# Vision tower on one core: order of the embedding's first loads, its weights in three transfers, small tables issued by the sync queue

### What does this kernel compute?

```python
def _L0_tok_ref(x, W, b, cls_token, pos_embedding):
    patches = x.reshape(Bc, C, nh, PH, nw, PW)
    patches = patches.transpose(0, 2, 4, 1, 3, 5).reshape(Bc, nh * nw, PATCH_DIM)   # 64 x 36 x 768
    tokens = jnp.einsum('bnp,dp->bnd', patches, W) + b                               # W is 256 x 768
    cls = jnp.broadcast_to(cls_token, (Bc, 1, D))
    tokens = jnp.concatenate([cls, tokens], axis=1)
    return tokens + pos_embedding
...
h = _L0_tok_ref(x, L0_tok_W, L0_tok_b, L0_tok_cls_token, L0_tok_pos_embedding)
h = h + _L0_attn_ref(_layernorm(h, axis=-1), ...)
h = h + _L0_ffn_ref(_layernorm(h, axis=-1), ...)    # top-1 of 8 experts
h = h + _L1_attn_ref(_layernorm(h, axis=-1), ...)   # Mamba-2, gate, norm
h = h + _L1_ffn_ref(_layernorm(h, axis=-1), ...)    # top-2 of 8 experts
```

### What was edited?

The sync queue requests the patches of tile 0 first, then `wT` in three transfers of two chunks each (256 KB) with a semaphore for each, then `base`, `pos` and `ident`, then the patches of tiles 1 and on. In tile 0, TensorE waits for each third of `wT` just ahead of its chunks; it waits for `loaded` (now 48, three transfers) only before the first transpose. The 20 transfers of `weights` and `small` are issued by the sync queue after the patches of the last tile and no longer by ScalarE's queue at tile 8.

```diff
+        WPARTS = 3
+        wT_in = [sem(f"wT_in{j}", c) for j in range(WPARTS)]
+        span = KP // WPARTS
...
         def _(sp):
-            sp.dma_start(wT[:, :, :], a["tok_WT"].rearrange("(c p) d -> p c d", p=128)).then_inc(loaded, 16)
-            sp.dma_start(base[0:TT, :], a["cls_or_b"]).then_inc(loaded, 16)
-            sp.dma_start(pos[0:TT, :], a["pos"]).then_inc(loaded, 16)
-            sp.dma_start(ident[:, :], a["ident"]).then_inc(loaded, 16)
+            rows = a["tok_WT"].rearrange("(c p) d -> p c d", p=128)
 
             def load(i, k):
                 reused(sp, embedded, i, NP)
                 sp.dma_start(patches[:, k, :, :], a["patchesT"][:, i, :, :]).then_inc(patches_in[k], 16)
+                if isinstance(i, int) and i == 0:
+                    for j in range(WPARTS):
+                        at = slice(j * span, (j + 1) * span)
+                        sp.dma_start(wT[:, at, :], rows[:, at, :]).then_inc(wT_in[j], 16)
+                    sp.dma_start(base[0:TT, :], a["cls_or_b"]).then_inc(loaded, 16)
+                    sp.dma_start(pos[0:TT, :], a["pos"]).then_inc(loaded, 16)
+                    sp.dma_start(ident[:, :], a["ident"]).then_inc(loaded, 16)
             run(sp, NT, NP, [(0, load)])
+            weights.issue(sp)
+            small.issue(sp)
 
         @block.tensor
         def _(pe):
-            pe.wait_ge(loaded, 64)
-
             def project(i, k):
                 pe.wait_ge(patches_in[k], (i - k) * (16 // NP) + 16)
                 reused(pe, h_done, i, 2)
                 for kc in range(KP):
+                    if isinstance(i, int) and i == 0 and kc % span == 0:
+                        pe.wait_ge(wT_in[kc // span], 16)
                     mm = nc.tensor.matmul(psE[0:TT, k % 2, 0:D], patches[:, k, kc, :], wT[:, kc, :],
                                           start=kc == 0, stop=kc == KP - 1)
                 mm.then_inc(embedded, 1)
-            run(pe, NT, NP, [(0, project), (3, lambda i, k: ln.turn(pe, i, k))])
+            def turn(i, k):
+                if isinstance(i, int) and i == 0:
+                    pe.wait_ge(loaded, 48)
+                ln.turn(pe, i, k)
+            run(pe, NT, NP, [(0, project), (3, turn)])
...
-            dve.wait_ge(loaded, 64)
+            dve.wait_ge(loaded, 48)
...
                     raw.issue(act, i // 2, i // 2 + 1)
-                if isinstance(i, int) and i == 2 * len(Split.NAMES):
-                    weights.issue(act)
-                    small.issue(act)
```

### Where does the old version spend its time?

The page is one execution under the profiler, slowest core; times in us unless marked ns, Lnnn a source line. Parts: engine busy times, 40 slices in busy tenths (PEclk is TensorE's granted clock), DMA queues, the critical chain, the costliest instruction groups (busy, mean ns, idle before and its releaser), DMA issues. The chain is left out here.

```text
span 1662.0 us, 32615 instructions
## 1 busy us (share of the span) xinstructions
PE 1362.2 (82%) x10510; PEld 1219.4 (73%) x10510; DVE 1009.8 (61%) x1804; ACT 850.1 (51%) x1776; POOL 437.2 (26%) x516
## 2 busy tenths in 40 slices
PE   7789999999985298899367998988772699999991
PEld 5578888888864298898356776766562599999991
DVE  3535666655676444545656889989657355555555
ACT  0234444444431075676356766666341477777770
POOL 1310000000005122221323566656420122222224
PEclk9899999999995598999568989998986799999995
DMA  7300000000003276671200000000010544534416
GB/s 234 99 1 2 2 1 2 1 0 0 0 1 116 85 241 213 231 258 43 63 0 1 1 1 1 0 0 0 1 46 16 184 159 158 172 138 156 158 48 182
DMA packets 63058, 125.24 MB, mean 75 GB/s; under 512 B 19196, under 2 KB 46105, under 8 KB 55048
## 3 DMA queue, kind: packets, MB, share of 16 engines
q1 hardware_dynamic: 51376, 100.76, 18.6%
q0 software_dynamic: 6720, 18.36, 3.5%
q10 hardware_dynamic: 4888, 5.20, 0.9%
HBM read 189.47 MB, written 16.60 MB: 124 GB/s over the span
## 5 line engine op out<-in xcount | busy, mean ns | idle before, releaser
L1801 PE MATMUL ffn_ps<-ffn_xbT,ffn_w 128*128 128x128 f32 x2240 | 272.5, 282 | 23.9 <-DMA ffn_bias<-in_b 23.8
L1801 PEld LDWEIGHTS ffn_ps<-ffn_xbT,ffn_w 128*128 128x128 f32 x2240 | 265.4, 198 | 27.0 <-issue 26.9
L1867 DVE TENSOR_TENSOR ffn_hid_low<-ffn_hid,ffn_hid_high 128x1024 fp32r<-128x1024 f32 x70 | 85.8, 1225 | 233.1 <-ACT ffn_hid_high L1843 233.1
L1837 ACT ACTIVATE ffn_hid<-ffn_ps,ffn_bias 128x128 f32<-128x128 f32 x560 | 159.7, 369 | 120.9 <-PE ffn_ps L1801 120.8
L1872 DVE TENSOR_TENSOR ffn_w_low<-ffn_w,ffn_w_high 128x2048 fp32r<-128x2048 f32 x70 | 160.5, 2292 | 39.1 <-ACT ffn_w_high L1849 39.1
L1814 PE MATMUL ffn_ps<-ffn_w_high,ffn_hid_high 128*128 128x256 f32 x560 | 167.1, 298 | 12.6 <-issue 6.7
L1710 POOL DMA_INDIRECT ffn_y_rows<-ffn_yb,ffn_target x70 | 69.2, 989 | 373.4 <-DVE ffn_yb L1861 373.4
L1814 PE MATMUL ffn_ps<-ffn_w_low,ffn_hid_high 128*128 128x256 f32 x560 | 161.0, 288 | 0.0
L1814 PE MATMUL ffn_ps<-ffn_w_high,ffn_hid_low 128*128 128x256 f32 x560 | 161.0, 288 | 0.0
L1397 DVE SCALAR_TENSOR_TENSOR m_acc<-m_raw,conv_w,m_acc 128x111 f32<-128x111 f32 x396 | 151.1, 450 | 12.5 <-ACT m_acc L1326 11.0
L1849 ACT ACTIVATE ffn_w_high<-ffn_w 128x2048 fp32r<-128x2048 f32 x70 | 133.0, 1900 | 1.1 <-DMA ffn_w<-in_W 1.1
(11 more groups left out here) (253 smaller groups left out, 3365.6 us busy)
## 6 DMA issues: line engine op xcount, KB each, us to landing
ffn_w<-in_W SPq DMA_DIRECT2D x140, 1024.0 KB
ffn_bias<-in_b SPq DMA_DIRECT2D x70, 128.0 KB
patches<-in_patchesT SPq DMA_DIRECT2D x22, 333.0 KB
ffn_yg<-ffn_y_rows SPq DMA_DIRECT2D x21, 288.0 KB, 5.1
ffn_x_rows<-xr SPq DMA_DIRECT2D x22, 111.0 KB
ffn_x_rows<-ln_xn SPq DMA_DIRECT2D x22, 111.0 KB
out<-h SPq DMA_DIRECT2D x7, 288.0 KB
ffn_xb<-ffn_x_rows,ffn_source POOLq DMA_INDIRECT x70, 3.7
```

The source lines that it names most:

```text
L1801: mm = nc.tensor.matmul(ps1[:, (s * NU + u) % 4, q * BLOCK:(q + 1) * BLOCK], w1[:, s, kc, f * 128:(f + 1) * 128], xbT[:, s, kc, :], start= ...
L1837: ins = nc.scalar.activation(hid[:, f, :], ps1[:, (s * NU + u) % 4, q * BLOCK:(q + 1) * BLOCK], ACT.Silu, bias=bias1[:, s, f:f + 1])
L1867: nc.vector.tensor_tensor(hidl[:, k % 2, :, :], hid[:, :, :], hidh[:, k % 2, :, :].bitcast(F32), ALU.subtract).then_inc(hid_low, 1)
```

### How fast was the old version?

| what | value |
|---|---|
| time, median of 3 runs | 1666.54 us (1662.55 to 1676.63) |
| the profiled execution's own time | 1663.82 us |
| its span in the profile | 1662.0 us |
| mean granted TensorE clock | 0.894 of full speed |
| busy: PE, DVE, ACT | 1362.2, 1009.8, 850.1 us |
| 36.0 to 47.2 us | PE busy 11.15 of 11.20 us, granted clock 1.00 |
| 47.2 to 56.0 us | PE busy 0.00 of 8.80 us, granted clock 0.71 |
| 56.0 to 61.6 us | PE busy 5.55 of 5.60 us, granted clock 0.54 |
| 61.6 to 92.0 us | PE busy 26.92 of 30.40 us, granted clock 1.00 |
| first 120 us, sync queue / ScalarE's queue | 8.58 MB / 5.20 MB |

### What was expected?

TensorE was taken to set the embedding's pace, the rest of the stage following it. Savings of 11.2 + 3.5 us less a 1 us charge gave 13.7 us off 1666.5, so about 1653 us, range 1645 to 1661.

### Did it help?

The edit saved 1.2% of the run time.

The kernel with the change took 1649.48 us (median of 4 runs, 1645.00 to 1652.79) and the kernel before 1667.62 us (median of 4, 1662.55 to 1676.63) on the same chip: a ratio of 0.9884, with a 95% interval of 0.9834 to 0.9933. That is 18.1 us less, with an interval of some 11 to 28 us.

The account below looks back on a forecast made before the run.

Parts of the forecast that it names:

- the gap and the slow tile behind it: Embedding's middle, around ScalarE's 20 issues at tile 8: TensorE's 8.90 us idle and 2.3 us of half-clock tile vanish, 11.2 us.
- The start, forecast at 3.5 us: Embedding's start: first matmul, at 11.82 us, needs only first patches and a third of the weights; 3.5 us saved, within 2 to 5.
- The charge of 1 us for the sync engine at the block's end: End of the embedding's block: sync engine, after 16.6 us of issues, arrives at 78.3 us, others at 77.4 us; costs 1 us.
- The way to a slower kernel that was named: Embedding block's end: sync engine's issues take some 33 us, it arrives at about 95 us instead of 92; time about 1669 us.
- Nothing later changes: Stages after the embedding: no change in time, since the tables are wanted long after.

### Why was the prediction right, and where its terms were off?

**The main cause of the shorter time: ScalarE's queue is rid of a burst of 20 issues.** Before, ScalarE issued 20 table transfers in a row at tile 8, 16.25 us in which it copied no transposed tile; TensorE, with two PSUM buffers for its transposes, stood still for 8.90 us. With only the tables moved to the sync queue the kernel took 1651.4 us beside 1666.5, a ratio of 0.991 (0.9875 to 0.9945), and with only the start changed 1665.2 us, 0.9988 (0.9964 to 1.0011). The whole change, in the same rounds, took 1650.8 us, 0.9909. The tables are all of the gain that can be told in the whole time; the gain of the start is seen only at the end of its stage.

**The forecast that the gap and the slow tile behind it, 8.9 + 2.3 = 11.2 us, vanish in full was right.** In the kernel with only the tables moved the way from the end of the fourth tile to the attention fell from 69.96 to 58.31 us, by 11.6 us. Nothing refilled it. That it is a matter of ScalarE's queue time in one burst, and not of the traffic of small transfers, was shown by leaving all 20 on ScalarE and spreading them over twelve tiles: 0.8 us of TensorE's wait for ScalarE was left, and the attention began at 84.3 instead of 94.8 us. The Trainium skill states in "DMA: Bandwidth & Descriptors", section "Issuing engines are not separate DMA queues", that the transfers run on the same 16 DMA engines whichever engine starts them and that the choice saves only issue time on the sequencer. As to the issue time these runs agree: it was what the move took from ScalarE, 16.25 us without a copy that TensorE needed.

**The start, forecast at 3.5 us, was worth 2.9 us on the mean; the size was about right, and the path was not.** The forecast lowered the gain because transfers requested behind the first third of the weights share the DMA engines with it, which would hold the first matmul back. The first matmul moved by the whole 7.1 us, from 11.82 to 4.75 us. What took part of the gain back was the next tile, which the forecast did not look at: its patches arrive at 12.0 to 12.5 us, hardly later than the first matmul of before, and TensorE waits 2.0 to 3.0 us for them. In one trace the fourth tile was done 4.6 us earlier than before, in the next 2.9 us. Over four traces with the early loads and three without, the means differ by 2.9 us, but single traces by 1.4 to 4.6 us, so that the forecast of 3.5, within 2 to 5, came out near is in part luck.

Sharing between requests is the smaller part of that tile's lateness: with the patches of tiles 2 and 3 requested only after those of tile 1 had landed, tile 1 started 1.0 us sooner, and tile 2 then waited 2.1 us. The larger part is that three of the 16 parts of its transfer come last: with those two tiles held back 13 parts had landed by 7.9 us and the last at 11.1 us. It was so in the kernel before, where 13 parts of tile 0 had landed by 7.4 us and the last at 11.7 us, just ahead of the first matmul. The small operands `base` and `pos`, requested ahead of the late tile, are a likely reason; no run moved them, and it stays open.

The clock behind the wait differed too. After 3.0 us of waiting the granted clock was 0.50 and the next three tiles took 9.47 us; after 2.04 us in another execution of the same kernel it was 1.00 and they took 8.02 us. In the trace's record of the clock it rose at 8.7 us, before the wait, and fell at 12.1 us in the first of these two, and rose at 10.6 us, within the wait, in the second, whose first tile had therefore run slowly throughout (5.43 us against 4.73). The forecast had no term for the wait of the second tile nor for the slow first matmuls. The Trainium skill's page "TensorE: Matmul & The Clock Gate", section "What's actually happening", says that the throttled state is the default and that activity releases it, and that the gate's measuring runs free of the kernel's start. With the first the traces agree: TensorE's first matmuls are slow wherever they stand, 7 records from 12.5 to 14.5 us and 10 from 16.5 to 18.5 us in the kernel before, 6 from 7 to 9 us and 11 from 14.5 to 16.5 us in the changed one. With the second, one kernel at 1.00 and at 0.50 in the same place is compatible; no run here shows it.

**The charge of 1 us for the sync engine at the block's end was wrong; it is 0.** The forecast let the sync engine reach the block's end 0.9 us late. The step that failed took over the 16.6 us that the 20 issues had needed on ScalarE's queue. On the sync queue they took 12.95 us (60.38 to 73.33), and ScalarE's last copy ends at 75.81 us, so the sync engine is 2.5 us early. The way to a slower kernel that was named, a sync engine late at the block's end, is real but was not met: with 18 tables issued a second time and waited for, 7.9 us of issues and 2.4 us of landing more, the attention began at 88.3 us instead of 78.6 to 80.4.

**"Nothing later changes" holds for the work and not for its time.** The embedding became 16.2 us shorter in the first pair of traces and the whole execution 13.2 us. In the changed kernel the last part of the attention ran at a granted clock of 0.83 instead of 1.00, and the attention took 487.8 instead of 483.3 us; what follows it took 1.5 us less. Four of eight traces have the slow attention, all four with the early start, but one with the early start has not, so the cause is not shown. Nor is it needed to explain why the whole change measured no faster than the tables alone: what follows the attention took from 1076.9 to 1092.5 us in the eight traces, and a gain of 3 us at the start is less than the intervals of some 6 us either way that the two ratios have.

The sum was 11.2 + 3.5 - 1 = 13.7 us and 1653 us. The stage gave 11.6 + 4.6 = 16.2 us in the first trace of the whole change and 11.5 + 2.9 = 14.4 us in the second, and the medians give 18.1 and 15.7 us. The time, 1649.5 us, lies within the range of 1645 to 1661 us. The largest term was right by its mechanism. That the total came within 3.5 us is in part luck, since the charge and the path of the start were off and the later stages scatter by more than either. Whether the gain is over or under 1% the runs do not settle: the ratios are 0.9884 and 0.9909, and both intervals hold 0.99.

### What carries over to other kernels?

Issues on a compute engine's queue stand in front of its own work: ScalarE began no copy for 16.25 us while it issued 20 transfers. Look in the timeline for such runs of issues, and compare their length with what the buffers behind that engine bridge, here 7.8 to 8.1 us. A burst can go to a queue with slack, or be spread out one or two at a time, and the two were worth nearly the same here, 11.6 and 10.4 us; if it goes to the sync queue, count when that engine reaches the end of the block. An earlier first matmul is worth only as much as the second tile's data allow, so forecast when these land, to the last of their 16 parts. A change of a few microseconds is better read at the end of its stage than in a total that scatters by more.

### What did the runs show of the hardware?

The time of an issue depended on when it was issued, more than on its size. The two transfers of `rw` (256 and 8 KB) took 2.28 us behind the patches and `less_e`, and 0.89 us when issued again 11 us later; `less_e`, of 3.5 KB, took 1.81 us and then 0.34 us; all 18 small tables took 12.3 and then 7.9 us. The 1 MB of the matrix `Wo_raw` took 0.40 us to issue on ScalarE's queue in the kernel before, and 4.12 us with the tables spread, when the DMA engines were busy 0.98 of the time (30 to 44 us). What makes an issue wait was not tried.

Of the 16 parts in which a transfer of patches lands, three came last in every trace: the sixteenth 4.3 us behind the thirteenth for tile 0 of the kernel before (11.69 and 7.42 us), 2.7 us for tile 1 of the changed kernel (12.19 and 9.52 us). With no other patches requested behind tile 1, the 16 DMA engines were busy 0.20 of the time from 7.5 to 10 us.

In the first microseconds the granted clock stands at 1.00 in the windows although TensorE's matmuls come more slowly than later: in the kernel before 7 records from 12.5 to 14.5 us and 10 from 16.5 to 18.5 us, while the trace's first record of the clock is its rise at 16.8 us. There the rate of the records tells more than the clock's column.

The attention, in code that did not change, took 483.0 to 484.1 us in four executions and 487.4 to 487.9 us in four others, with the granted clock of its last part at 1.00 or at 0.83 to 0.87. The low clock was seen only where the embedding's start had been changed, some 400 us before, but not in every such execution.
